# C products of group 3 moved from GpSimd to VectorE in the last two channel tiles of every chunk

### What does this kernel compute?

```python
dts = jax.nn.softplus(jnp.einsum('blr,re->ble', dt, W_dt) + b_dt)
A = -jnp.exp(A_log.astype(jnp.float32))
dA = jnp.exp(dts[..., None] * A[None, None])
dBu = dts[..., None] * Bm[:, :, None, :] * hs_ble[..., None]

def step(state, inp):
    a, bu, c = inp
    state = a * state + bu
    y = jnp.einsum('ben,bn->be', state.astype(dtype), c)
    return (state, y)
init = jnp.zeros((b, E, N), dtype=dtype)
_, ys = lax.scan(step, init, (dA.transpose(1, 0, 2, 3), dBu.transpose(1, 0, 2, 3), Cm.transpose(1, 0, 2)))
scan_out = ys.transpose(1, 2, 0)
y = (scan_out + hidden * D[None, :, None]) * jax.nn.silu(gate)
return jnp.einsum('bel,eh->blh', y, W_out)
```

### What was edited?

The table of groups whose C product GpSimd makes has four groups for each of the first six channel tiles, and three for tiles 6 and 7. In those two tiles group 3 is scanned into a_p, and VectorE multiplies it by C right after the scan.

```diff
-POOL_GROUPS = [(0, 2, 3, 5)] * ET
+POOL_GROUPS = [(0, 2, 3, 5)] * 6 + [(0, 2, 5)] * 2
```

### What does the profiler show before the change?

One profiled execution on the slowest core, in us unless ns is written; L12 is line 12 of the kernel. 1 busy time (PEld: TensorE's weight loads), 2 busy tenths in 40 slices (PEclk: granted clock), 3 DMA queues, 4 the chain that ended last, 5 costly groups with the idle time before them and its releaser, 6 DMA issues. The chain is left out here.

```text
span 2849.8 us, 27439 instructions
## 1 busy us (share of the span) xinstructions
PE 2617.7 (92%) x6576; PEld 1178.4 (41%) x6576; DVE 2171.5 (76%) x2767; ACT 1528.4 (54%) x2593; POOL 2184.9 (77%) x1270
## 2 busy tenths in 40 slices
PE   6889998999999999999999999986769999999998
PEld 3334333443433344443434344332324446665443
DVE  3699899999989999998999999899625431223666
ACT  3747656765965676596567668555321112221443
POOL 0799999999999999999999999999506550002763
PEclk9999999999999999999999999999989999999999
DMA  4423511131131122113113111300045435886542
GB/s 143 178 81 103 190 34 52 44 135 56 45 143 41 52 70 110 56 41 139 46 52 109 70 59 34 134 30 19 27 178 200 133 123 164 273 270 225 167 128 84
DMA packets 130502, 301.76 MB, mean 106 GB/s; under 512 B 22848, under 2 KB 23104, under 8 KB 125856
## 3 DMA queue, kind: packets, MB, share of 16 engines
q1 hardware_dynamic: 96928, 243.61, 25.3%
q0 software_dynamic: 25088, 39.59, 4.1%
q10 hardware_dynamic: 8320, 16.78, 1.6%
HBM read 243.05 MB, written 101.19 MB: 121 GB/s over the span
## 5 line engine op out<-in xcount | busy, mean ns | idle before, releaser
L480 POOL TENSOR_TENSOR h_buf<-dtu,b_bc 128x1024 f32<-128x1024 f32 x512 | 1197.3, 2361 | 19.0 <-issue 8.0
L858 PE MATMUL y_p<-h_buf,ident 128*128 128x512 f32 x2048 | 975.2, 608 | 77.0 <-POOL h_buf L493 74.0
L662 ACT ACTIVATE a_p<-dts,par 128x512 f32<-128x512 f32 x1024 | 662.5, 680 | 419.9 <-DVE h_buf L1019 348.9
L493 POOL TENSOR_TENSOR h_buf<-h_buf,c_bc 128x1024 f32<-128x1024 f32 x256 | 603.6, 2358 | 43.4 <-DVE h_buf L1008 32.8
L858 PEld LDWEIGHTS y_p<-h_buf,ident 128*128 128x128 f32 x2048 | 386.5, 194 | 594.4 <-issue 441.3
L1008 DVE TENSOR_TENSOR_SCAN h_buf<-a_p,state,h_buf 128x512 f32<-128x512 f32 x256 | 313.2, 1267 | 28.7 <-POOL h_buf L480 18.3
L1008 DVE TENSOR_TENSOR_SCAN a_p<-a_p,state,h_buf 128x512 f32<-128x512 f32 x256 | 314.4, 1274 | 18.4 <-POOL h_buf L480 14.3
L1008 DVE TENSOR_TENSOR_SCAN a_p<-a_p,h_buf 128x512 f32<-128x512 f32 x256 | 299.0, 1214 | 28.6 <-POOL h_buf L480 18.0
L1008 DVE TENSOR_TENSOR_SCAN h_buf<-a_p,h_buf 128x512 f32<-128x512 f32 x256 | 297.3, 1206 | 27.3 <-ACT a_p L662 12.0
L1019 DVE TENSOR_TENSOR h_buf<-a_p,c_bc 128x1024 f32<-128x1024 f32 x256 | 311.7, 1218 | 3.3
L790 PE MATMUL hid_p<-xnt,wp 128*128 128x512 f32 x448 | 217.5, 608 | 26.5 <-DVE edge L982 17.1
(11 more groups left out here) (178 smaller groups left out, 3210.0 us busy)
## 6 DMA issues: line engine op xcount, KB each, us to landing
b_bc<-bc_scratch SPq DMA_DIRECT2D x64, 512.0 KB, 9.1
c_bc<-bc_scratch SPq DMA_DIRECT2D x64, 512.0 KB, 8.9
we<-in_wexp SPq DMA_DIRECT2D x32, 1024.0 KB, 7.0
wp<-in_wpack SPq DMA_DIRECT2D x66, 256.0 KB, 2.7
xe_scratch<-xft ACTq DMA_DIRECT2D x8, 2048.0 KB, 7.6
xe<-xe_scratch SPq DMA_DIRECT2D x32, 512.0 KB, 3.8
ye_scratch<-yo POOLq DMA_DIRECT2D x32, 512.0 KB, 7.4
wg<-in_wgate SPq DMA_DIRECT2D x56, 256.0 KB, 2.7
```

Of the source, the lines that this page charges most:

```text
L480: nc.gpsimd.tensor_tensor(h_buf[:, g % RING], dtu[:, e % 2, :].unsqueeze(1).to_broadcast((P, GN, CH)), b_bc[:, g * GN:(g + 1) * GN, :], AL ...
L493: nc.gpsimd.tensor_tensor(h_buf[:, g % RING], h_buf[:, g % RING], c_bc[:, g * GN:(g + 1) * GN, :], ALU.mult).then_inc(g_cp, 1)
L662: nc.scalar.activation(bank_of(g, k), dts[:, e % 2, :], ACT.Exp, scale=a_neg[:, e, n:n + 1]).then_inc(a_exp, 1)
L858: mm = nc.tensor.matmul(y_p[:], ident[:], h_buf[:, g % RING, k, :], start=False, stop=(g == NG - 1 and k == GN - 1))
```

### What were the times without the change?

| what | us |
|---|---|
| median of 3 runs | 2851.03 |
| lowest and highest run | 2850.27, 2857.24 |
| the profiled execution's own time | 2851.49 |
| its span in the profile | 2849.8 |
| TensorE busy | 2617.7 (92%) |
| GpSimd (POOL) busy | 2184.9 (77%) |
| VectorE (DVE) busy | 2171.5 (76%) |
| ScalarE (ACT) busy | 1528.4 (54%) |

### What was predicted before the run?

GpSimd was taken to set the pace of the state part, with TensorE and VectorE close behind. Gains of 8 us (even chunks), 2 us (odd) and 3 us (last) made 13, less 2 gave 11 us: 2840 us, between 2829 and 2853.

### Faster or slower?

The kernel needs nearly the same time, 0.3% less.

The kernel after takes 2845.04 us (median of 11 runs, 2840.51 to 2850.24), the kernel before 2853.41 us in 11 runs taken beside it. The ratio is 0.997 with a 95% interval of 0.9961 to 0.998: 8.4 us less, between 5.7 and 11.1 us. The profiled execution after took 2845.51 us, with a span of 2843.5 us.

A forecast was written before the change was run, and what follows sets the result against it.

The forecast's parts named there:

- TensorE would keep most of the gain from arriving: Tiles 6 and 7: most of GpSimd's 38 us would not arrive, because the change leaves TensorE's work there as it was.
- VectorE's wait in the even chunk for the sum of tile 6: Even chunk, before gating: VectorE already waits 1.7 us for this sum, given beside TensorE's unchanged work.
- 2 us for each even chunk: Tiles 6 and 7 of the four even chunks: 2 us gained in each, 8 us together.
- 0.7 us for each odd chunk: Tiles 6 and 7 of three odd chunks: 0.7 us gained in each, 2 us together, as VectorE is nearly full too.
- 3 us for the last chunk: Last chunk, neither TensorE nor VectorE full: most of the two products gained, 3 us in all.
- The discount for knock-on losses: Last chunk: 4 us lowered to 3 us for rounding and knock-on losses at the starts of chunks.
- 2 us off for the 4.1 us wait at the chunk's end: Chunk's end: a 4.1 us wait for nothing visible stays and may grow, so some 2 us come off the 13 us.
- The way to the other side: VectorE late in tile 6, odd chunks 3 us slower each: VectorE's product delays ScalarE's next bank; odd chunks' scans slip 3 us each, even gain nothing: about 2860 us. Slower by over 0.3%: 0.10.

### Why was the prediction right, and where it missed?

The main cause of the measured 8.4 us is this: the change takes 38 us from GpSimd, but in seven of eight chunks TensorE's matmuls of channel tiles 6 and 7 stand back to back (59.41 us before, 59.42 us after, in an even chunk), so that most of GpSimd's lead turns into waits. Only the last chunk, where TensorE has half the matmuls, gains in these tiles. With half of TensorE's gate projections in the stretch left out, the same change was worth 15.2 us; with VectorE's convolution shortened there, 7.2 us. So TensorE, and not VectorE, kept the gain back.

- **2840 us, between 2829 and 2853; faster likeliest.** Measured 2845.04 us, or 8.4 us less than before where 11 were forecast. That is 0.29%, just short of "faster by over 0.3%" (chance 0.55) and inside "within 0.3%" (0.35); the interval, 0.2 to 0.39%, leaves open which of the two it is.
- **TensorE would keep most of the gain from arriving.** It did. The sign was VectorE's wait in the even chunk for the sum of tile 6, which grew from 1.7 to 2.90 us. TensorE's busy time of 61 of 61 us meant what it said here, since 140 matmuls at 0.43 us are 60 us. The Trainium skill's page "Perfetto Trace Analysis", section "Identifying the Most-Contended Engine", calls matmul busy time no good measure of headroom and takes the busy share of weight loads with the rate of useful work instead. By the weight loads alone, 24.8 of 61 us in this stretch, TensorE would seem to have room. The timeline's missing gaps and the run with fewer projections decide that it has none.
- **2 us for each even chunk.** The sum over the four was 8 us. GpSimd did gain 2.2 us inside tiles 6 and 7 (it led by 2.35 us at tile 6 and by 4.56 us at the next chunk). What stayed on TensorE was 0.4, 1.9, 1.5 and 0.5 us, 4.3 us in all, half of the forecast. The gain that stayed came at the chunk's end, where GpSimd starts the next chunk's input terms after a wait of 4 to 5 us and TensorE used to wait 2.27 us for VectorE's gating (0.43 us after).
- **0.7 us for each odd chunk.** Nothing. The prediction put VectorE at 58.9 of 60 us there; a stretch of the same length after has 58.72 (for the even chunk it said 56.5 of 61, where its own numbers give 56.2, and the stretch after has 57.64). In tile 6 VectorE is full: GpSimd, spared 2.35 us, waited 3.14 us for a scan and ended the tile 0.9 us worse off; it got this back in tile 7. TensorE's starts did not move.
- **3 us for the last chunk.** Measured in the traces, 4.65 us in the whole change and 4.64 us with the change made in that chunk alone, nearly the two products. The discount for knock-on losses was not borne out there. The size is less sure than the two numbers look: without the change, the last tile's length was 25.4 us in two traces and 28.2 and 28.4 us in two others that don't differ in it.
- **2 us off for the 4.1 us wait at the chunk's end.** The wait grew only to 4.75 us, and the loss was elsewhere: 2.7 us in tiles 0 to 6 of the chunks. Some of it, 0.8 us behind the first chunk, stands beside a longer wait of VectorE for x_in from the DMA queue (1.42 us, 0.60 before) and for TensorE's last sum (2.91 us, 1.25 before). The larger part, 2.2 us in one chunk, stands beside two stretches of lower granted clock (0.79 and 0.72, where the kernel before had 1.00); in the second, four matmuls took 3.64 us instead of 1.98. The prediction had no term for the clock. The same two stretches stand in three of the four traces that carry the change in this chunk and in none of the four others, so they go with the change; what brings them on stays open.
- **The way to the other side: VectorE late in tile 6, odd chunks 3 us slower each.** VectorE was late, by 0.9 us on GpSimd, and TensorE's backlog hid it.

The mechanism was right, but the terms missed in both directions (3.7 and 2 us too much for the even and odd chunks, 1.7 us too little for the last), so that the total came near in part by luck. By their times alone the two halves of the change (last chunk 2.4 us, the seven others 2.2 us, each uncertain by some 2.5 us) don't settle the split. The traces show where the time is gained and where not, each in one execution.

### What carries over to other kernels?

When work is moved from the fullest engine to its neighbour, look stage by stage for a third engine with no gaps in its timeline: there the stage keeps its length, whatever the first engine is spared. Compare where each engine starts on the same tile in both traces. An offset that grows on the relieved engine and stays on another names the engine that holds the stage. What an engine gains there counts only where the other engine still has a wait to give up, here at the ends of the even chunks. Look at the granted clock as well, since a change of timing can move it.

### What did the runs show of the hardware?

GpSimd's products were no slower beside a busier VectorE: 2358 ns on average before and after, and the input terms 2361 and 2359 ns. The Trainium skill's page "SBUF — State Buffer", section "Summary: rules for kernel authors", says that an operation of GpSimd that reads SBUF and one of VectorE with two SBUF inputs block each other. VectorE's product here reads one operand from PSUM and one from SBUF, and the trace agrees that it blocks nothing.

A slightly lower clock went with the change. Over their runs, the three kernels with the change in seven or eight chunks and TensorE's full work had a mean granted clock of 0.9770 to 0.9776, those without it, or with it in the last chunk alone, 0.9783 to 0.9788. Among the runs of the kernel before, one with 0.001 less took some 1.2 to 1.5 us longer. By these numbers the clock is worth an estimated 1 to 2 us of what the change did not gain.

The wait of GpSimd between two chunks (4.09 us before and 4.75 us after at one such place, 3.94 and 4.26 us at the other) was there only where an even chunk is followed by an odd one inside the loop, which is where the loop starts over. Nothing visible ended it, but for the 4.26 us, which ended with a sum of TensorE. No run here tried it apart.
